# Smaller first loads, masks inside batch 0, relative attention's fronts interleaved, Gelu ahead of the copy

**Profiler page.** One profiled execution on the slowest core, in us unless ns is written; L12 is line 12 of the kernel. 1 busy time (PEld: TensorE's weight loads), 2 busy tenths in 40 slices (PEclk: granted clock), 3 DMA queues, 4 the chain that ended last, 5 costly groups with the idle time before them and its releaser, 6 DMA issues.

```text
span 1718.2 us, 43781 instructions
## 1 busy us (share of the span) xinstructions
PE 1428.4 (83%) x17646; PEld 877.7 (51%) x17681; DVE 983.7 (57%) x2543; ACT 747.1 (43%) x1928; POOL 237.5 (14%) x202
## 2 busy tenths in 40 slices
PE   3988889685399999999958899889988998999462
PEld 2343443572166676766633466346634663466351
DVE  4364543426477777777724676477647665676422
ACT  1313223240166665666613375327632762277120
POOL 1010110225130030200010200030003000200113
PEclk9999999796699999999978999899989998999796
DMA  9600000112230100100031000000000000000012
GB/s 346 230 17 1 17 7 1 30 54 72 83 138 4 24 20 10 34 4 15 4 84 31 1 2 5 1 7 2 5 1 7 2 2 1 7 2 2 23 44 60
DMA packets 61784, 60.07 MB, mean 35 GB/s; under 512 B 27920, under 2 KB 46992, under 8 KB 60432
## 3 DMA queue, kind: packets, MB, share of 16 engines
q1 hardware_dynamic: 59536, 53.07, 9.7%
q0 software_dynamic: 2048, 4.20, 0.8%
HBM read 32.73 MB, written 24.51 MB: 33 GB/s over the span
## 4 chain that ended last, share of the span: by engine, by line
PE 71%; DVE 16%; issue 4%; ACT 3%; DMA 2%; POOL 2%; SPq 2%; ACTq 0%; POOLq 0%; DVEq 0%
PE ps L1022 7%; PE ps L1396 6%; PE ps L496 5%; PE ps L1415 5%; PE ps L1002 4%; PE ps L1429 4%; PE ps L1012 4%; DVE arena L578 4%; PE ps L1040 4%; PE ps L258 3%; PE ps L1384 3%; PE ps L470 3%; PE ps L1054 2%; PE ps L1438 2%; PE ps L1732 2%
## 5 line engine op out<-in xcount | busy, mean ns | idle before, releaser
L1152 DVE TENSOR_REDUCE nmax<-ps 128x1 f32<-128x512 f32 x256 | 166.8, 684 | 58.3 <-PE ps L1012 57.6
L1472 ACT ACTIVATE arena<-ps,arena 128x512 f32<-128x512 f32 (+3 forms) x256 | 135.3, 531 | 119.3 <-DVE arena L1532 112.9
L1532 DVE TENSOR_REDUCE arena<-ps 128x1 f32<-128x512 f32 (+3 forms) x256 | 124.3, 487 | 79.0 <-PE ps L1400 76.9
L1112 ACT ACTIVATE arena<-ps,nmax 128x512 f32<-128x512 f32 x172 | 118.8, 691 | 83.0 <-DVE nmax L1152 81.8
L1415 PE MATMUL ps<-sqc,arena 128*128 128x128 f32 x640 | 106.8, 288 | 19.9 <-DVE arena L1540 19.7
L578 DVE TENSOR_REDUCE arena<-ps 128x8 f32<-128x1232 f32 x64 | 89.2, 1438 | 36.4 <-PE ps L458 36.4
L1160 DVE COPY arena<-ps 128x512 f32<-128x512 f32 x128 | 88.0, 688 | 35.6 <-PE ps L1022 34.0
L1396 PE MATMUL ps<-arena 64*128 64x384 f32 (+3 forms) x512 | 106.2, 493 | 0.0
L1540 DVE TENSOR_SCALAR arena<-arena 128x512 f32<-128x512 f32 (+3 forms) x256 | 100.7, 394 | 9.1
L258 PE MATMUL ps<-sel,identb 128*128 128x512 bf16 x385 | 101.3, 418 | 3.1 <-issue 2.6
L590 DVE RECIPROCAL arena<-ps 128x128 f32<-128x128 f32 x8 | 7.7, 959 | 166.3 <-PE ps L496 166.3
(11 more groups left out here) (353 smaller groups left out, 2738.7 us busy)
## 6 DMA issues: line engine op xcount, KB each, us to landing
xs_d<-onehot SPq DMA_DIRECT2D x3, 3072.0 KB, 30.8
cw<-in_cw SPq DMA_DIRECT2D x2, 2048.0 KB, 12.2
rv<-in_rv SPq DMA_DIRECT2D x2, 1536.0 KB, 18.0
late<-in_gw SPq DMA_DIRECT2D x3, 1024.0 KB, 10.1
arena<-xs_d SPq DMA_DIRECT2D x46, 64.0 KB, 1.7
xs_d<-arena SPq DMA_DIRECT2D x46, 64.0 KB, 1.6
xs_d<-onehot SPq DMA_DIRECT2D x1, 2560.0 KB, 22.7
onehot<-q_s SPq DMA_DIRECT2D x96, 8.0 KB
```

Source lines behind the costliest of these rows:

```text
L1112: nc.scalar.activation(PB[k % 6], ps[:, k % 5, :], ACT.Exp, bias=nmax[:, u:u + 1], accum_out=rsum[:, b % 2, u:u + 1]).then_inc(SD["exp"], 1)
L1152: nc.vector.tensor_reduce(nmax[:, k % NU:k % NU + 1], ps[:, k % 5, :], AX.X, ALU.max, negate=True)\
L1472: nc.scalar.activation(TF["p%d" % (n % 2)][:, h * S:h * S + wd], ps[:, FSB[n % 2][h], 0:wd], ACT.Exp, bias=TF["nmax"][:, k4:k4 + 1], accum ...
L1532: nc.vector.tensor_reduce(TF["nmax"][:, k4:k4 + 1], ps[:, FSB[n % 2][h], 0:wd], AX.X, ALU.max, negate=True)\
```

**Timings so far.**

- measured, 3 executions: 1720.84 us median (1718.67 to 1723.17)
- the profiled execution's own time: 1719.98 us
- its span in the profile: 1718.2 us
- busy: PE 1428.4 us (83%), VectorE 983.7 (57%), ScalarE 747.1 (43%), GpSimd 237.5 (14%)
- chain that ended last: PE 71%, DVE 16%, issue 4%, ACT 3%, DMA 2%, POOL 2%, SPq 2%
- 0 to 40 us: PE busy 14.85 us, DVE 16.48; DMA engines 96% busy, 341 GB/s
- 1600 to 1660 us: PE busy 31.68 us, granted clock 0.82 of full speed
- 1660 to 1718 us: PE busy 18.80 us, granted clock 0.76

**Task.**

```python
x += linear_attention(norm(x))        # A: relu(q)*dec, relu(k)*dec, 16 heads of 8
x += cross_attention(norm(x), ctx, mask_SxS2, mask_BxS2)   # B: 154 keys, two masks
x += experts_top1(norm(x))            # C: 8 experts, gelu(x W1 + b1) W2 + b2
x += relative_attention(norm(x))      # D, below
x += cross_attention(norm(x), ctx, causal)                 # E
h = norm(x); h = h + causal_attention_16_heads(rms(h))     # F
x += h + moe(rms(h))                  # G, below

# D: heads are regrouped across the batch: row m of q_resh mixes all four batches
q, k, v = (heads(h @ W.T + b) for W, b in ((Wq, bq), (Wk, bk), (Wv, bv)))
score_1 = einsum('bhqd,bhkd->bhqk', q, k)
score_2 = einsum('qmd,qkd->qmk', q_resh, rel_k[clip(i - j, -128, 128) + 128])
attn = softmax((score_1 + score_2) / sqrt(8))
out  = attn @ v + (the same regrouping of attn) @ rel_v[...]

# G: each token gets one expert's y, chosen by capacity
y = (gelu(x @ w2[e] * (x @ w1[e]))) @ w3[e]
```

**Modification.** The first group of constants is cut to what batch 0's first stage needs; the mask inputs, the causal masks and the later bias rows go to the second group, with their own places in the arena. VectorE prepares the masks after batch 0's first norm, and TensorE, ScalarE and VectorE transpose them after the first norm of stage B. GpSimd's two subtractions on the table rv move from the start of relative attention into batches 1 and 2 of stage B. In the fronts, the norm of batch b+1 runs ahead of the evictions of batch b, q, k and v alternate between two sets of banks, batch 0's own queries are reloaded and built during batch 1, half of the other queries during batch 2, the last reloads are issued from two queues as soon as the last queries are stored, and the reload of v is waited for later. G's ScalarE loop applies Gelu of tile s ahead of the copy for tile s+1.

```diff
             dve_norm(dve, ch, b, "A", src=xin)
             if b:
                 dve_C_choose(dve, ch, b - 1)
+            else:
+                dve_prepare(dve)
             dve_X_values(dve, b, "B")
...
             act_root(act, b, k, then=ACT.Exp)
+            if k == "B" and b == 0:
+                act_masks(act)
             act_transpose(act, b, k)
...
             y = own_x(b) if k == "B" else x
             dve_norm(dve, ch, b, k, src=y)
+            if k == "B" and b == 0:
+                dve_masks(dve)
...
+        def pe_masks(pe):
+
+            pe.wait_ge(SH[0]["xn"], turn("B", 0)[1] * NT + 1)
+            pe.wait_ge(s_zero, 2)
+            pe.wait_ge(s_prep, 4)
+            for j in range(NPER):
+                at = j * P % KP
+                for i in range(NT):
+                    ins = nc.tensor.matmul(ps[:, 2 + j, i * P:(i + 1) * P], amask[:, i, at:at + P], identb[:, :],
+                                           start=True, stop=True)
+                ins.then_inc(s_flip, 1)
+            for j in range(NPER):
+                at = j * P % KP
+                nc.tensor.matmul(ps[:, j // 4, j % 4 * P:j % 4 * P + P], selw[:, j, :], identb[:, :], start=True, stop=True)
+                o = ps[:, 7, j * KP:(j + 1) * KP] if j < 3 else ps[:, 1, P + (j - 3) * KP:P + (j - 2) * KP]
+                nc.tensor.matmul(o[:, 0:P], xmask[:, 0, at:at + P], identb[:, :], start=True, stop=True)
+                nc.tensor.matmul(o[:, P:KP], xmask[:, 1, at:at + P], identb[:, 0:KP - P], start=True, stop=True)
+                for b in range(B):
+                    ins = nc.tensor.matmul(ps[:, 1, 480 + b * NPER + j:481 + b * NPER + j], kmask[:, b, at:at + P], identb[:, 0:1],
+                                           start=True, stop=True)
+            ins.then_inc(s_flip, 1)
+
+        def act_masks(act):
+            for j in (0, 2, 4):
+                act.wait_ge(s_flip, j + 1)
+                nc.scalar.copy(amaskT[:, j, :], ps[:, 2 + j, :]).then_inc(s_flipped, 1)
+            act.wait_ge(s_flip, NPER + 1)
+            nc.scalar.copy(sel[:, 0:4, :].rearrange("p a n -> p (a n)"), ps[:, 0, :]).then_inc(s_flipped, 1)
+
+        def dve_masks(dve):
+            for j in (1, 3):
+                dve.wait_ge(s_flip, j + 1)
+                nc.vector.tensor_copy(amaskT[:, j, :], ps[:, 2 + j, :]).then_inc(s_flipped, 1)
+            dve.wait_ge(s_flip, NPER + 1)
+            nc.vector.tensor_copy(sel[:, 4, :], ps[:, 1, 0:P]).then_inc(s_flipped, 1)
+            flat = xmaskT[:, :, :].rearrange("p j n -> p (j n)")
+            nc.vector.tensor_copy(flat[:, 0:3 * KP], ps[:, 7, 0:3 * KP]).then_inc(s_flipped, 1)
+            nc.vector.tensor_copy(flat[:, 3 * KP:5 * KP], ps[:, 1, P:P + 2 * KP]).then_inc(s_flipped, 1)
+            nc.vector.tensor_copy(kcol[:, :, :].rearrange("p b j -> p (b j)"), ps[:, 1, 480:480 + B * NPER]).then_inc(s_flipped, 1)
+
+        def dve_prepare(dve):
+
+            dve.wait_ge(s_const[1], 16 * len(GROUPS[1]))
+            nc.vector.tensor_copy(xmask[:, :, 0:KP], xmask_in)
+            nc.vector.tensor_copy(xmask[:, :, KP:KW], xmask_in[:, :, 0:KW - KP])
+            for mask, given in ((amask, amask_in), (kmask, kmask_in)):
+                nc.vector.memset(mask[:, :, KS:KP], MASKED)
+                nc.vector.tensor_scalar(mask[:, :, 0:KS], given[:, :, :], MASKED, None, ALU.mult)
+                ins = nc.vector.tensor_scalar(mask[:, :, KP:KW], given[:, :, 0:KW - KP], MASKED, None, ALU.mult)
+            ins.then_inc(s_prep, 1)
+            nc.vector.tensor_copy(cpick[:, :, :], causal_in[:, 0:2, :])
+            nc.vector.tensor_copy(cmask[:, :, :], causal_in[:, 2:4, :])
+            nc.vector.tensor_reduce(pcol[:, :], vmask[:, :, :], AX.X, ALU.max).then_inc(s_prep, 1)
+            dve.wait_ge(s_prep, 5)
+            nc.vector.tensor_scalar(pcol[:, :], pcol[:, :], 1.0, -MASKED, ALU.subtract, ALU.mult).then_inc(s_prep, 1)
...
         def pe_D0(pe, b):
             pe_transpose(pe, b, "D")
-            nc.tensor.matmul(ps[:, 1, :], w["D_q"], xnT[:, :], start=True, stop=True).then_inc(SD["kp"], 1)
-            nc.tensor.matmul(ps[:, 2, :], w["D_k"], xnT[:, :], start=True, stop=True).then_inc(SD["kp"], 1)
+            if b >= 2:
+                pe.wait_ge(SD["qt"], 2 * b - 2)
+                pe.wait_ge(SD["kt"], b - 1)
+                pe.wait_ge(SD["v"], b - 1)
+            k0 = 1 + 3 * (b % 2)
+            nc.tensor.matmul(ps[:, k0, :], w["D_q"], xnT[:, :], start=True, stop=True).then_inc(SD["kp"], 1)
...
         def act_D0(act, b):
-            act_root(act, b, "D")
+            if b == 0:
+                act_root(act, 0, "D")
             act_transpose(act, b, "D")
+            if b + 1 < B:
+                act_root(act, b + 1, "D")
             kb = COLB.index("D_bk")
             act.wait_ge(SD["kp"], b * 3 + 2)
             if b:
-                act.wait_ge(SD["spill"], b * 64)
-            nc.scalar.activation(TD0["kt"], ps[:, 2, :], ACT.Identity, bias=colb[:, kb:kb + 1]).then_inc(SD["kt"], 1)
+                act.wait_ge(SD["spill"], b * 48)
...
+        def dve_D0_norm(dve, ch, b):
+            dve_C_add(dve, ch, b)
+            if b:
+                dve.wait_ge(SH[0]["tr"], turn("D", b)[1])
+            dve_norm(dve, ch, b, "D", src=own_x(b))
+
         def dve_D0(dve, ch, b):
-            dve_C_add(dve, ch, b)
-            dve_norm(dve, ch, b, "D", src=own_x(b))
+            if b == 0:
+                dve_D0_norm(dve, ch, 0)
+            if b + 1 < B:
+                dve_D0_norm(dve, ch, b + 1)
             qb = COLB.index("D_bq")
+            k0 = 1 + 3 * (b % 2)
             dve.wait_ge(SD["kp"], b * 3 + 1)
             if b:
-                dve.wait_ge(SD["spill"], b * 64)
+                dve.wait_ge(SD["qsp"], b * 16)
             for z in range(2):
                 nc.vector.tensor_scalar(q_t[:, z * S // 2:(z + 1) * S // 2].rearrange("p (i r w) -> p i r w", i=DK, r=2),
-                                        by_unit(ps[:, 1, :], z), colb[:, qb:qb + 1], SOFT, ALU.add, ALU.mult)\
+                                        by_unit(ps[:, k0, :], z), colb[:, qb:qb + 1], SOFT, ALU.add, ALU.mult)\
                     .then_inc(SD["qt"], 1)
             dve.wait_ge(SD["kp"], b * 3 + 3)
+            if b:
+                dve.wait_ge(SD["spill"], b * 48)
             nc.vector.tensor_tensor(TD0["v"].rearrange("p (i n) -> p i n", i=NT),
-                                    ps[:, 3, :].rearrange("p (i n) -> p i n", i=NT),
+                                    ps[:, k0 + 2, :].rearrange("p (i n) -> p i n", i=NT),
                                     row["D_bv"].unsqueeze(1).to_broadcast([P, NT, P]), ALU.add).then_inc(SD["v"], 1)
+            if b == 1:
+                build_own(dve, nc.vector, 0)
+            if b == 2:
+                build_first(dve, 0)
 
         def sp_D0(sp, b):
-            one = lambda a: a[bass.ds(b, 1)].rearrange("o p n -> p (o n)")
+            one = lambda a, b: a[b:b + 1].rearrange("o p n -> p (o n)")
             sp.wait_ge(SD["qt"], b * 2 + 2)
-            sp.dma_start(one(q_s), q_t[:, :]).then_inc(SD["spill"], 16)
-            sp.dma_start(one(x_s), own_x(b).rearrange("p i n -> p (i n)")).then_inc(SD["spill"], 16)
+            sp.dma_start(one(q_s, b), q_t[:, :]).then_inc(SD["qsp"], 16)
+            if b + 1 == B:
+                sp.wait_ge(SD["qsp"], 16 * B)
+                sp_D_other(sp, 0, b, (0,))
+            sp.dma_start(one(x_s, b), own_x(b).rearrange("p i n -> p (i n)")).then_inc(SD["spill"], 16)
             sp.wait_ge(SD["kt"], b + 1)
-            sp.dma_start(one(k_s), TD0["kt"]).then_inc(SD["spill"], 16)
+            sp.dma_start(one(k_s, b), TD0["kt"]).then_inc(SD["spill"], 16)
             sp.wait_ge(SD["v"], b + 1)
-            sp.dma_start(one(v_s), TD0["v"]).then_inc(SD["spill"], 16)
-            sp.wait_ge(SD["spill"], b * 64 + 64)
-
+            if b + 1 == B:
+                sp.dma_start(VT[0], one(v_s, 0)).then_inc(SD["ldv"], 16)
+            sp.dma_start(one(v_s, b), TD0["v"]).then_inc(SD["spill"], 16)
+            sp.wait_ge(SD["spill"], b * 48 + 48)
+            if b + 1 < B:
+                sp.wait_ge(SD["qsp"], 16 * b + 16)
+                sp_D_other(sp, 0, b, (0, 1))
+            if b == 0:
+                sp.dma_start(QO, one(q_s, 0)).then_inc(SD["ldk"], 16)
+                sp.dma_start(KT[0], one(k_s, 0)).then_inc(SD["ldk"], 16)
+
+        def act_D0_other(act):
+            act.wait_ge(SD["qsp"], 16 * B)
+            sp_D_other(nc.scalar, 0, B - 1, (1,))
 
         LD = 16 * (3 + 32)
...
-            dve.wait_ge(SD["ld"], LD)
-            build_own(nc.vector, 0)
-            build_other(nc.vector, 0, (1,))
+            build_second(dve, 0)
...
+        def build_first(dve, b):
+            dve.wait_ge(SDq[0], 16 * 16)
+            build_other(nc.vector, b, 0, 0, 8, 0)
+            build_other(nc.vector, b, 1, 0, 8, 2)
+
+        def build_second(dve, b):
+            dve.wait_ge(SDq[1], 16 * 16)
```

(149 more changed lines are left out.)

40 lines of the change are left out of this document (14 added, 26 removed).

**Outcome.** Faster: a run takes 2.6% less time than it did.

The changed kernel took 1677.53 us (median of four, 1668.13 to 1680.41) against 1719.76 us before: the ratio is 0.9744, 95% interval 0.9700 to 0.9789, so about 42 to 44 us less. The profiled execution had a span of 1673.6 us against 1718.2.

The account below looks back on a forecast made before the run. The prediction took three stretches, start, relative attention's fronts and last tile loop, each to lie on the chain that sets the end, with TensorE's work there untouched: 1720.8 - 2 - 22 - 15 = 1682 us, range 1670 to 1693.

Parts of the forecast that it names:

- the start: Until cross attention's scores: smaller first loads gain about 10 us, mask turning costs 8 to 9 back, net 2 us gained.
- the fronts of relative attention: Up to scores(0): moved subtraction, own queries and half the others moved into batches; scores(0) near 441, 22 us gained.
- the last tile loop: Gelu first leaves TensorE bound by its own work and some register loads, period near 2.37 us; 15 us over 22 periods.
- 0.88 us wait for Gelu: Last tile loop: TensorE waits this long in each 3.07 us period, as Gelu stands behind the next tile's copy.
- GpSimd's 13.25 us subtraction: Fronts: it held VectorE's scaling for 14.80 us, undisturbed about 1.1; moved to earlier batches, it frees nearly 14 us.
- the own queries' build wait for a reload: Fronts: own queries (7.43 us), moved into the batches, wait there for a reload and hold up the next norm.
- SyncE's small loads delay the last queries: Fronts: the queue's 8 small loads per batch, 0.6 us each in the trace, delay the last queries.
- the earlier value additions: Start: value additions would begin near 22.5 us instead of 33 in the trace, about 10 us gained.
- turning the masks in the path: Start: 4 us of TensorE, 1.5 of last copies and 3.5 of warming matmuls before cross attention; 8 to 9 us back.
- way to a slower kernel: Whole kernel: stalled batches, costly mask turning, chained reloads and load-bound tile loop give about 1730 us; slower by over 0.3%: 0.02.
- the subtraction to stall the batches: Slower case, earlier batches: the moved subtraction stalls VectorE in both batches that it moves to, 14 us.
- the chained reloads: Slower case, fronts of relative attention: the chained reloads give back the fronts' gain.

**Why the prediction was right in total and wrong on the start.**

The prediction said 1682 us from three terms, the start 2 us shorter, the fronts of relative attention 22 and the last tile loop 15. The measured time is 1677.5 us, against 1719.8 before. Main cause of the outcome: Gelu ahead of the copy took TensorE's wait out of the last tile loop (20.7 us in the traces), and the fronts of relative attention became 22.8 us shorter, by moving GpSimd's subtraction, which had held VectorE (12.5 us when moved alone), and by their new order.

1. **The tile loop: right mechanism, undersized.** The prediction said that TensorE's 0.88 us wait for Gelu goes and that a period falls from 3.07 to about 2.37 us, TensorE-bound. The reordering alone, put into the kernel before, gave 1700.2 us against 1719.8, and the loop from the first hidden product to the last result went from 70.5 to 49.7 us. The mis-sized term is the 15 us: 0.88 us over 22 periods is already 19.4, and the period measured is 2.2 us, since the whole wait went. What then limits it isn't TensorE but SyncE's queue: a store and a load, each 1.1 us from issue to issue. With one register read fewer per tile there the loop took 46.7 us instead of 49.9.

2. **The fronts: right in mechanism, and in size as a whole.** The prediction put scores(0), the first score products of relative attention, near 441 us instead of 462.8 and the gain at 22. (Its sum takes the start's 2 us besides, with which they would come near 439.) They came at 443.2 us, 58.1 us after the first gather instead of 80.9, so 22.8 us less; the other traces with all of the new fronts have 57.2 to 59.2. The prediction named GpSimd's 13.25 us subtraction as what held a scaling on VectorE for 14.80 us, and put nearly 14 us on moving it. Moved alone, it brought the scaling to 1.11 us, that stretch to 68.4 us and the kernel to 1708.5 us. With the subtraction put back into the changed kernel the stretch took 63.5 us, and there an operation on 128x4 elements took 9.33 us. The two halves overlap: the move alone is worth 12.5 us, the new order with the subtraction in its old place 17.4, both 22.8. The prediction also had the own queries' build wait for a reload and SyncE's small loads delay the last queries: the build idled 1.84 us for its reload, and SyncE issued the small loads in groups of eight that took 4.9 to 5.4 us each, and two of these groups stand in the chain of the changed kernel. By the Trainium skill, "SBUF — State Buffer", section "Who interferes with whom", GpSimd and VectorE share a pair of ports under an exclusive lock; the 9.33 and 14.80 us of VectorE's operations beside the subtraction agree. The builds point the same way: the own queries' took 7.43 us beside a GpSimd build of 5.72 and takes 3.78 us now that it runs alone; that saving of 3.65 us was not foreseen.

3. **The start: wrong, in sign.** The prediction granted 10 us for the earlier value additions and took back 8 to 9 for turning the masks in the path. Both were measured close to that: 10.1 us gained, 9.3 lost. The step that failed is the silent one between them, that TensorE's products keep their durations (an idle TensorE stood only in its way to a slower kernel, with no term in the sum). They wait 5.6 us for the mask preparation, and the granted clock, 1.00 at the same work in the kernel before, is 0.50 (the 1.2 GHz level) from about 25 us on; the key-value and output products of the linear attention took 2.42 and 2.23 us where they had taken 1.49 (in two halves) and 1.19, the bias 2.00 instead of 1.05, and 3.4 us went. Of the 9.3 us, about 1.3 are the clock too: the 14 warming matmuls ahead of the scores took 4.52 us, and 3.20 where a run had the clock at 1.00 there. So the first scores came 2.6 us later instead of 2 us sooner. With 22 matmuls that nothing reads in that idle stretch the clock was 0.84 from 25 to 35 us, the same products took 1.53 and 1.25 us and the first scores came 3.4 us sooner, at 49.86 us. By the Trainium skill, "TensorE: Matmul & The Clock Gate", section "What's actually happening", the clock follows how busy the engine has been; the two traces agree.

4. **The way to a slower kernel** needed, first, the subtraction to stall the batches, 14 us. It ran 6.68 us in each of two batches, inside 21.8 us in which VectorE had no work, and a batch kept its 71.7 us. The start lost 2.6 us and not 10, the chained reloads left the fronts their gain, and the tile loop did become bound by its loads and stores, but at 2.2 us a tile instead of 3.07.

5. **The total was close partly by luck.** The start came out 4.6 us worse than forecast and the tail nearly 6 better. Another 4.0 us lie between scores(0) and the last send of rows, where the work is the same but for the first waits and builds of relative attention. That stretch took 1149.1 us before and 1145.1 after, and from 1138.5 to 1150.0 in the traces of the other kernels tried, so the 4 us are within its scatter and can't be put down to the change.

**What to carry to other kernels.**

Ask of a long GpSimd operation not whether GpSimd is free but what VectorE does meanwhile: 13 us off the chain held even a 128x4 operation on it, and the same work was free where VectorE waited for TensorE. In a loop over tiles, an engine that serves two tiles should do first what the busiest engine is waiting for; then look at the queues that issue the loop's transfers, as they may be the next limit. An earlier start is worth only what the first wait behind it leaves, and an idle stretch ahead of TensorE's work is paid twice when the clock falls.

**What the runs showed that was not expected.**

- **A common stop in the interleaved fronts.** In the changed kernel VectorE idles 4.92 us ahead of the statistics of batch 2 and ScalarE 6.48 us ahead of its copy, both until 407.44 us, though TensorE's transposes, which they wait for, are recorded as ended at 404.6. All five traces with interleaved fronts have it (3.7 to 4.9 us on VectorE), none of the three others. It falls into the spills and gathers of 401 to 407 us, in which a fetch of instructions also appears. SyncE, too, stands for 3.42 us in it, up to 406.92 us, with nothing shown that it waits for, and the chain that ended last runs through SyncE here and not through VectorE. Whether TensorE waited for its instructions wasn't tried; the cause stays open.
- **SyncE's pace.** Reading a row number into a register and issuing a transfer takes 1.1 us, of which the issue is 0.33 to 0.36; with the read left out the store's issue followed 0.44 us behind the load's.
- **The first matmuls ran slowly though the granted clock reads 1.00.** The first ten context products took 2.34 us at 11.5 us in the changed kernel and 1.28 us at 26.2 us in the kernel before, both in stretches shown at 1.00; the largest duration of one was 422 ns against a median of 275. This points to the lower level at 11.5 us, so at the start of a trace the durations are to be read beside the granted clock.
- **Scatter of a fixed program.** The 1140 us from scores(0) to the last send of rows ahead of G's tiles differ by up to 11.5 us between traces in which they do nearly the same work. Differences of the size of the start's are only read from milestones in the trace, not from medians of the whole.
